# Low-rank parts merged into the gate and up weight tiles, with a new order of the steps

## The edit

The low-rank part of every gate and up tile is multiplied out as well, four products of 128 columns for each tile (64 rows of A's and B's copies, which hold high and low parts), and added to the staged tile by VectorE ahead of the split. All 33 merged tiles are stored, and the second half reads them instead of the original weights. The products with the tokens, their operand and its steps are gone. Even and odd tiles use two PSUM banks from the fourteenth tile on. A staging tile of the first half is free once its store has landed. The scheduler's estimated durations and lags are changed, and its table of priorities has one entry for each kind of step, block and half, in place of some twenty groups; so the order of the steps after attention changes throughout, in the mixer and the fourth block too. Most of the changed estimates and of the new table's 130 entries are left out below.

```diff
...
-        full2, merged_d = (nc.dram_tensor(name, (len(HT), P, D), F32).ap() for name in ("full2", "merged_d"))
+        merged_w = nc.dram_tensor("merged_w", (len(HT), 3, P, D), F32).ap()
+        full2 = nc.dram_tensor("full2", (len(HT), P, D), F32).ap()
...
-            items = [(k, i, j) for k in range(KD) for i, j in COMBOS] + ([None] if s == 1 else [])
-            edge = (0, 5, 9, 13) if s == 1 else (0, 4, 8, 12)
+            items = [(k, i, j) for k in range(KD) for i, j in COMBOS]
+            edge = (0, 4, 8, 12)
...
+        def merged_bank(q):
+            return bank[6 if q > 12 and q % 2 else 5]
+
+        def merged_free(q):
+            if q == 13:
+                return [("xt_lo", 0, NT - 2)]
+            return [("merge", *divmod(q - (2 if q > 14 else 2 if q == 14 else 1), 3))] if q else [("y_wo", FIRST_WO[-1])]
...
-                free = [("w_lo",) + TILES[w - STAGED]] + [("d_keep", TILES[w - STAGED][2])] * (TILES[w - STAGED][3] == 2) if w >= STAGED else []
+                free = [("w_lo",) + TILES[w - STAGED]] + [("d_keep", *TILES[w - STAGED][2:])] * (w < STAGED + 3 * NM) if w >= STAGED else []
                 put("SP", 0.6, "w_in", s, ch, m, c, after=free + ([("q_keep", m, c)] if s == 3 else []), lag=6.0 if s == 1 else 9.0)
                 ready = ("w_in", s, ch, m, c)
-                if c == 2 and s == 1 and ch == 0:
-                    put("PE", 0.4, "merged", m, after=(("side_lo", 2), ("merge", m - 1), ("lora_x", 0)), rank=0)
-                    put("DVE", 0.75, "merge", m, after=(("merged", m), ready))
-                    put("SP", 0.6, "d_keep", m, after=(("merge", m),), lag=5.0)
-                    ready = ("merge", m)
+                if s == 1 and ch == 0:
+                    put("PE", 0.3, "merged", m, c, after=[("side_lo", k) for k in ((2,) if c == 2 else (0, 1))] + merged_free(3 * m + c), rank=0)
+                    put("DVE", 0.75, "merge", m, c, after=(("merged", m, c), ready), rank=1 if c == 2 else 0)
+                    put("SP", 0.6, "d_keep", m, c, after=(("merge", m, c),), lag=5.0)
+                    ready = ("merge", m, c)
                 if c < 2:
...
-                    main(0.235 * len(parts_of(s, part)), "gate_up", s, ch, m, g, part, after=start + [("lora_x", ch)] * (s == 1 and part == 2))
+                    main(0.2285 * len(parts_of(s, part)), "gate_up", s, ch, m, g, part, after=start)
...
-        def lora_tokens(ch):
-            main(2.9, "lora_xa", ch, after=(("side_lo", 0), ("side_lo", 1), *turned_tiles(0, ch), ("merge", NM - 1 if ch else -1)))
-            put("ACT", 0.65, "lora_xh", ch, after=(("lora_xa", ch),) + ((("gate_up", 1, 0, NM - 1, 1, 2),) if ch else ()), rank=0)
-            put("DVE", 1.5, "lora_x", ch, after=(("lora_xh", ch), ("side_lo", 2)), rank=0)
...
-        URGENT = {('boundary', 0, 0): 9, ('boundary', 1, 0): 387, ('boundary', 1, 1): -19, ('boundary', 2, 0): 48, ('boundary', 2, 1): 43, ('boundary', 3, 0): -31,
-                  ('boundary', 3, 1): -139, ('dequant', 0, 0): -9, ('evict', 0, 0): 238, ('ffn', 1, 0): -44, ('ffn', 1, 1): 32, ('ffn', 3, 0): -133,
-                  ('ffn', 3, 1): 43, ('lora', 0, 0): 296, ('mixer', 0, 0): 344, ('mixer', 1, 0): 23, ('weights', 1, 0): -155, ('weights', 1, 1): -54,
-                  ('weights', 3, 0): -86, ('weights', 3, 1): -189}
+        URGENT = {('active', 0): 1850, ('active', 1): 1498, ('affine', 0): 1753, ('affine', 1): 2258, ('bout_hi',): -10, ('bout_lo',): 253,
+                  ('carry',): -292, ('cos_in', 0): 760, ('cos_in', 1): 2061, ('cos_out', 0): 1782, ('cos_out', 1): 2146,
...
+            def merged_kept(q):
+                sp.wait_ge(sem(f"merged_out{q % STAGED}"), 16 * (q // STAGED + 1))
...
-                        if TILES[w - STAGED][0] == 1 and TILES[w - STAGED][1] == 0 and TILES[w - STAGED][3] == 2:
-                            sp.wait_ge(sem(f"d_kept{TILES[w - STAGED][2]}"), 16)
+                        if w < STAGED + 3 * NM:
+                            merged_kept(w - STAGED)
                     if s == 3:
                         kept(sp, m, c)
-                    elif ch and c == 2:
-                        sp.wait_ge(sem(f"d_kept{m}"), 16)
+                    elif ch:
+                        merged_kept(3 * m + c)
                     dst = raw[:, w % STAGED, :]
                     if c < 2:
-                        src = (a["gu_t"][m, c] if s == 1 else full13[m, c].rearrange("p (k h) -> p k h", k=KD))[:, :, 0:n]
+                        src = (a["gu_t"][m, c] if (s, ch) == (1, 0) else (merged_w if s == 1 else full13)[m, c].rearrange("p (k h) -> p k h", k=KD))[:, :, 0:n]
                         dst = dst.rearrange("p (k h) -> p k h", k=KD)[:, :, 0:n]
                     else:
-                        src = (merged_d[m] if s == 1 and ch else a["down_t"][HT[m][0]:HT[m][0] + n] if s == 1 else full2[m])[0:n]
+                        src = (merged_w[m, 2] if s == 1 and ch else a["down_t"][HT[m][0]:HT[m][0] + n] if s == 1 else full2[m])[0:n]
...
-                    m, n = i[0], hid(i[0])
-                    after(sp, e, "merge", m)
-                    sp.dma_start(merged_d[m, 0:n], raw[0:n, TILES.index((1, 0, m, 2)) % STAGED, :]).then_inc(sem(f"d_kept{m}"), 16)
+                    m, c = i
+                    n, q = hid(m), 3 * m + c
+                    after(sp, e, "merge", m, c)
+                    dst, src = merged_w[m, c], raw[:, q % STAGED, :]
+                    if c < 2:
+                        dst, src = (w.rearrange("p (k h) -> p k h", k=KD)[:, :, 0:n] for w in (dst, src))
+                    else:
+                        dst, src = dst[0:n], src[0:n]
+                    sp.dma_start(dst, src).then_inc(sem(f"merged_out{q % STAGED}"), 16)
...
-                        ins = nc.vector.tensor_tensor(lora_a_lo[:, :, :], a_raw[:, :, :], lora_a_hi[:, :, :].bitcast(F32), ALU.subtract)
+                        ins = nc.vector.scalar_tensor_tensor(out=lora_a[:, :], in0=a_hi[:, :].bitcast(F32), scalar=low_rows[:, 1:2],
+                                                             in1=a_raw[:, :], op0=ALU.mult, op1=ALU.add)
...
-                        nc.vector.memset(lora_x[:, :, :].bitcast(F32), 0.0)
...
-                elif what == "lora_x":
-                    after(dve, e, "lora_xh", i[0])
-                    after(dve, e, "side_lo", 2)
-                    if i[0]:
-                        after(dve, e, "gate_up", 1, 0, NM - 1, 1, 2)
-                    for g in range(2):
-                        rows = slice(64 * g, 64 * g + 64)
-                        ins = nc.vector.scalar_tensor_tensor(out=lora_x[rows, g, :], in0=lora_x_hi[rows, :].bitcast(F32), scalar=low_rows[rows, 1:2],
-                                                             in1=bank[5][rows, :], op0=ALU.mult, op1=ALU.add)
-                    ins.then_inc(sem("lora_x"), 1)
                 elif what == "merge":
-                    m, n = i[0], hid(i[0])
-                    w = TILES.index((1, 0, m, 2))
-                    dve.wait_ge(sem(f"raw{w % STAGED}"), 16 * (w // STAGED + 1))
-                    after(dve, e, "merged", m)
-                    nc.vector.tensor_tensor(raw[0:n, w % STAGED, :], raw[0:n, w % STAGED, :], bank[5][0:n, :], ALU.add).then_inc(sem("merge"), 1)
+                    m, c = i
+                    n, q = hid(m), 3 * m + c
+                    dve.wait_ge(sem(f"raw{q % STAGED}"), 16 * (q // STAGED + 1))
+                    after(dve, e, "merged", m, c)
+                    w, low_rank = raw[:, q % STAGED, :], merged_bank(q)
+                    if c < 2:
+                        w, low_rank = (part.rearrange("p (k h) -> p k h", k=KD)[:, :, 0:n] for part in (w, low_rank))
+                    else:
+                        w, low_rank = w[0:n], low_rank[0:n]
+                    nc.vector.tensor_tensor(w, w, low_rank, ALU.add).then_inc(sem("merge"), 1)
...
-                elif what == "lora_xa":
-                    ch = i[0]
-                    for k in range(2):
+                elif what == "merged":
+                    m, c = i
+                    n, q = hid(m), 3 * m + c
+                    hidden, dst = slice(HT[m][0], HT[m][0] + n), merged_bank(q)
+                    for free in merged_free(q):
+                        after(pe, e, *free)
+                    for k in (2,) if c == 2 else (0, 1):
                         after(pe, e, "side_lo", k)
-                    for tile in turned_tiles(0, ch):
-                        after(pe, e, *tile)
-                    if ch:
-                        after(pe, e, "merge", NM - 1)
-                    split_product(bank[5][:, :], lambda i, k: (lora_a_hi, lora_a_lo)[i][:, k, :],
-                                  lambda i, k: XT[i][:, k, ch * 512:ch * 512 + 512], range(KD)).then_inc(sem("lora_xa"), 1)
-                elif what == "merged":
-                    m, n = i[0], hid(i[0])
-                    if m:
-                        after(pe, e, "merge", m - 1)
+                    if c == 2:
```

(56 more changed lines are left out.)

100 lines of the change are left out of this document (58 added, 42 removed).

## The computation

```python
def _matmul_lora(x, w, a, b, scale=1.0):
    out = jnp.einsum('bsd,hd->bsh', x, w)
    out = out + jnp.einsum('bsr,hr->bsh', jnp.einsum('bsd,rd->bsr', x, a), b) * scale
    return out
gate = _matmul_lora(x, gate_w, gate_a, gate_b)      # 512 -> 1376
up = _matmul_lora(x, up_w, up_a, up_b)              # 512 -> 1376
hidden = jax.nn.silu(gate) * up
out = _matmul_lora(hidden, down_w, down_a, down_b)  # 1376 -> 512
...
x = x + _layernorm(_L0_attn_ref(_layernorm(x, axis=-1), ...), axis=-1)
x = x + _layernorm(_L0_ffn_ref(_layernorm(x, axis=-1), ...), axis=-1)
x = x + _layernorm(_L1_attn_ref(_layernorm(x, axis=-1), ...), axis=-1)
x = x + _layernorm(_L1_ffn_ref(_layernorm(x, axis=-1), ...), axis=-1)
```

## The kernel as it stood

| what | value |
|---|---|
| time, median of 3 runs | 773.2 us (773.01 to 778.76) |
| profiled execution, its own time | 767.69 us |
| its span | 765.9 us |
| TensorE (PE) busy | 725.4 us, 95% |
| VectorE (DVE) busy | 522.0 us, 68% |
| ScalarE (ACT) busy | 396.4 us, 52% |
| GpSimd (POOL) busy | 465.8 us, 61% |
| chain that ended last | PE 72%, DVE 9%, POOL 7%, ACT 4%, issue 3%, DMA 3% |
| HBM read, written | 74.58 MB, 27.00 MB |

### One profiled run, no edit

One profiled execution on the slowest core, in us unless ns is written; L12 is line 12 of the kernel. 1 busy time (PEld: TensorE's weight loads), 2 busy tenths in 40 slices (PEclk: granted clock), 3 DMA queues, 4 the chain that ended last, 5 costly groups with the idle time before them and its releaser, 6 DMA issues.

```text
span 765.9 us, 13055 instructions
## 1 busy us (share of the span) xinstructions
PE 725.4 (95%) x4471; PEld 537.7 (70%) x4471; DVE 522.0 (68%) x1138; ACT 396.4 (52%) x698; POOL 465.8 (61%) x677
## 2 busy tenths in 40 slices
PE   8999899999989989989989999999989999999995
PEld 7888455555545677867867877776777777688884
DVE  6986677777757598768658765988976766820115
ACT  5321488888868854534225446435455644543411
POOL 4635434543344336947467867958896885894833
PEclk9999999999989999999999999999999999999998
DMA  9004855566670013756762444535254231242301
GB/s 332 17 1 104 298 173 171 167 192 193 205 283 1 14 43 120 232 166 193 255 188 81 144 130 129 172 103 159 82 158 120 77 91 45 78 149 73 101 1 55
DMA packets 56994, 101.39 MB, mean 132 GB/s; under 512 B 13728, under 2 KB 17312, under 8 KB 55008
## 3 DMA queue, kind: packets, MB, share of 16 engines
q1 hardware_dynamic: 53392, 81.88, 34.8%
q0 software_dynamic: 3072, 18.09, 6.6%
q10 hardware_dynamic: 464, 0.59, 0.3%
HBM read 74.58 MB, written 27.00 MB: 133 GB/s over the span
## 4 chain that ended last, share of the span: by engine, by line
PE 72%; DVE 9%; POOL 7%; ACT 4%; issue 3%; DMA 3%; SPq 1%; DVEq 0%; ACTq 0%; POOLq 0%
PE psum L1718 23%; PE psum L1738 13%; PE psum L1559 7%; PE psum L1838 5%; PE psum L1825 5%; PE psum L1615 4%; PE psum L1529 3%; POOL wgu_lo L888 2%; POOL h_lo L893 2%; PE psum L1769 1%; PE psum L1619 1%; PE psum L1817 1%; PE psum L1761 1%; PE psum L1808 1%; PE psum L1535 1%
## 5 line engine op out<-in xcount | busy, mean ns | idle before, releaser
L1718 PE MATMUL psum<-xt_hi,wgu_hi 128*128 128x512 f32 (+1 forms) x352 | 140.2, 398 | 0.0
L1718 PE MATMUL psum<-xt_hi,wgu_lo 128*128 128x512 f32 (+1 forms) x352 | 138.7, 394 | 0.0
L1718 PE MATMUL psum<-xt_lo,wgu_hi 128*128 128x512 f32 (+1 forms) x352 | 138.1, 392 | 0.0
L888 POOL TENSOR_TENSOR wgu_lo<-raw,wgu_hi 128x512 fp32r<-128x512 f32 (+1 forms) x88 | 117.5, 1339 | 24.9 <-ACT wgu_hi L1068 24.2
L1484 DVE TENSOR_REDUCE negmax<-psum 128x2 f32<-128x512 f32 (+3 forms) x128 | 98.9, 821 | 39.3 <-PE psum L1619 39.0
L938 POOL TENSOR_SCALAR_AFFINE_SELECT probs<-probs 128x256 f32<-128x256 f32 x128 | 52.1, 408 | 98.4 <-ACT probs L1130 97.0
L1130 ACT ACTIVATE probs<-psum 128x1024 f32<-128x1024 f32 (+3 forms) x128 | 87.5, 704 | 23.0 <-PE psum L1825 20.6
L1068 ACT ACTIVATE wgu_hi<-raw 128x512 fp32r<-128x512 f32 (+1 forms) x88 | 54.4, 618 | 68.0 <-PE psum L1718 33.7
L1355 DVE TENSOR_TENSOR hf<-sg,psum 128x512 f32<-128x512 f32 (+1 forms) x44 | 30.0, 683 | 86.4 <-PE psum L1718 59.6
L888 POOL TENSOR_TENSOR wd_lo<-raw,wd_hi 128x512 fp32r<-128x512 f32 (+1 forms) x44 | 61.3, 1400 | 41.6 <-ACT wd_hi L1075 41.6
L1738 PE MATMUL psum<-wd_hi,h_hi 128*128 128x512 f32 (+1 forms) x176 | 73.1, 415 | 5.0 <-POOL h_lo L893 4.5
(11 more groups left out here) (223 smaller groups left out, 1547.1 us busy)
## 6 DMA issues: line engine op xcount, KB each, us to landing
raw<-full SPq DMA_DIRECT2D x60, 256.0 KB, 2.7
raw<-in_gu_t SPq DMA_DIRECT2D x40, 256.0 KB, 3.0
stage_w<-in_w SPq DMA_DIRECT2D x30, 256.0 KB, 3.1
full<-stage_w SPq DMA_DIRECT2D x30, 256.0 KB, 3.1
xt_hi<-turned POOLq DMA_DIRECT2D x7, 1024.0 KB, 5.4
xt_lo<-turned POOLq DMA_DIRECT2D x7, 1024.0 KB, 7.6
turned<-w_hi SPq DMA_DIRECT2D x52, 128.0 KB, 3.3
turned<-w_lo SPq DMA_DIRECT2D x26, 128.0 KB, 2.4
```

Source lines behind the costliest of these rows:

```text
L888: nc.gpsimd.tensor_tensor(lo, src, hi.bitcast(F32), ALU.subtract).then_inc(sem("w_lo"), 1)
L1718: ins = nc.tensor.matmul(bank[q % 3][0:n, :], (wgu_hi, wgu_lo)[hi_w][:, q % 4, k, 0:n], XT[hi_x][:, k, ch * 512:ch * 512 + 512], start=ite ...
```

## Expected

TensorE was taken to bind in the first feed-forward block, busy 85.4 of 90 us. Sum: 773.2 - 8 (net work) - 1.5 (stop) + 2.5 (new stops) - 4 (finer order) = 762 us, range 751 to 774.

## On the chip

The edit cost 2.0% of the run time.

The changed kernel takes 786.3 us (median of 4 runs), the kernel before 773.1 us in the same series: a ratio of 1.0199, 95% interval 1.0150 to 1.0248. It is slower, where 762 us was forecast. Each ratio here compares executions in the faster of the two states in which a kernel can run, so it is not quite the quotient of the medians (1.017 here).

The account below looks back on a forecast made before the run.

Parts of the forecast that it names:

- the 16.9 us: First feed-forward block, TensorE: 24 token products with A 5.4 us, 44 products with B 10.0 us, one stop 1.5 us removed.
- a gain of 4: Whole second part: its finer order may win back a few gaps of the later stages; 4 us counted.
- The added products: First feed-forward block, TensorE: 22 gate and up tiles, four products of 128 columns each, 0.4 us a tile, 9 us.
- Two to 3 us of new stops: First half: weight chain one product and addition longer, staging tile held until its store lands; 2 to 3 us charged.
- the stop of 1.5 us: TensorE ahead of the first down merge, which waits for the tokens' operand: this 1.5 us stop goes.
- the net of 8 us: First feed-forward block: TensorE work removed, 16.9 us, less 9 us added; about 8 us less.
- The way to a slower time that the prediction named: First half's DMA and VectorE crowded, splits late, mixer's steps moved badly: 1 us per tile, 784 us; slower by over 1% 0.11.

## Review

### Why the prediction was wrong

The forecast was 762 us, 11 us faster; the kernel takes 786.3 us, 13 us slower, with a ratio of 1.020 (1.015 to 1.025). The main cause is a trade that was sized wrong on both sides: the short products of each merge take 0.80 us where 0.4 was assumed, and 7.7 of the 16.9 us that they replace could not be won. With them came a disturbed order of steps, which cost 9 us where a gain of 4 had been counted. The traces of both kernels are cut at four events: the attention's last product with V, the last down product of the first feed-forward half, the first product of the fourth block, and the first of its second half. The three stretches between them became 9.9 us (140.2 to 150.1), 4.1 us (136.8 to 140.9) and 5.1 us (127.4 to 132.5) longer, and the one behind them stayed at 99.2 us. These traces put the kernels somewhat further apart than the medians do, and the first stretch varies by some 2 us from one execution to another.

**The added products: the term that was mis-sized most.** The four products of 128 columns that multiply out the low-rank part of one gate or up tile were put at 0.4 us, from four transposes of that width; 22 sets, 9 us. Measured in place, where TensorE ran at full clock, they take 0.80 us, 17.6 us in all. They use 64 of the 128 rows and stand between products of 128 rows. With one 64-row product of 512 columns instead of four a set still took 0.63 us; with the same four products over 128 rows, zeros in the other half, it took 0.45 us. So 0.35 us of each set is the change between heights, not the arithmetic. The transposes that the price was read from are of 128 rows: the width was matched and the height not. The last 0.05 us is how they were counted: from start to start the transposes take 0.36 us, but the product behind them is late too, and with it they take 0.45. With the sets over 128 rows the first stretch took 143.7 us against 150.1, part of which may be the clock (0.98 against 0.95); the whole kernel took 783.4 us, a ratio of 1.0176 (1.0119 to 1.0232), which the noise does not separate from the changed kernel's.

**The removed products: 16.9 us were counted, 9.2 could count.** The products that form the low-rank parts from the tokens had the right size, 0.227 us each. But one group of twelve token products with A (2.7 us) and 22 of the 44 products with B (5.0 us) lie between the first half's last down product and the fourth block. In this stretch the mixer's first half, a serial chain through VectorE, ScalarE, GpSimd and TensorE, has to finish before the fourth block can start, and it takes about as long as TensorE's products there. In the kernel before the chain's last step ended at 539.00 us and the fourth block began at 539.27 us, right behind the last down product, so TensorE looked 96% busy (131.7 of 136.8 us) and yet was not alone in setting the length. Leaving out the second half's 22 products with B alone changed the time by a factor of 0.9996 (0.9970 to 1.0022). With all token products and products with B gone and no merges in their place, in the old order, that stretch stayed at 136.4 us, TensorE's idle time in it grew from 5.1 to 10.0 us, and the stretch ahead of it fell by 10.7 us. Of the forecast gain 7.7 us were never to be had.

**The stops and the sum.** Two to 3 us of new stops were charged, and they did not come. In the first stretch TensorE stood idle 11.6 us before and 8.8 us after, 2.9 us less, of which the removed stop is 1.5; its waits for the tiles' additions fell from 4.6 to 2.3 us. What rose is its busy time, by 12.8 us (128.59 to 141.34). The sets less the removed products are 17.6 - 7.7 = 9.9 of these; the other 2.9 us go with a lower clock, 0.95 against 0.99, an estimate that the kernel before bears out, as the same products took 2.9 us more there in an execution with 0.96. Whether the change lowers the clock stays open: with the old scheduler's numbers the first stretch was as long (150.8 us) at 0.98. The sum also took the stop of 1.5 us off twice, once within the net of 8 us and once by itself; without that it gives 763.7 us.

**The new order: a gain of 4 us was counted, a loss of 9 us came.** In the two stretches behind the first half nothing is merged, and they grew from 136.8 to 140.9 us and from 127.4 to 132.5 us; the last, from which the gain was read, stayed at 99.2 us. The new priorities are not at fault by themselves: with the old estimates and priorities the merge gave 140.6 and 132.9 us, and a ratio of 1.020 as well. Nor is the merge's traffic: with the merges and their stores in, but every other step in the order of the kernel before, the stretches were 136.3 and 127.4 us. What cost the 9 us is that the scheduler, given other work to place, arranges the mixer's steps otherwise than in the order of before. In the changed kernel the main products of the second half end behind 537.1 us, the mixer's tail is then alone on the critical path until 559.5 us, and TensorE, waiting step by step, is granted 0.61 of its full clock there. What part of the 22 us the clock makes stays open: filling the waits with unread products raised it to 0.71 only, and the gap became 3.4 us longer.

**The way to a slower time that the prediction named.** It had stores and additions crowd VectorE and the DMA engines, the splits of most tiles come late, and the new order move the mixer's dependent steps badly, and it put 1 us on each of the 22 tiles: 784 us, near the measured time. The crowding is not in the trace: from 300 to 390 us VectorE was busy 68.2 us against 65.4, the DMA engines moved 226 GB/s against 210, and TensorE had 87.6 of 90 us. The mixer's steps did move badly, for the 9 us above. That the number came close is luck: it was 1 us of waiting for each tile, and what each tile cost was TensorE's own time.

**What was not shown.** The kept order did not make the whole kernel faster (787.4 us), since that run put all merges through one bank and its first stretch took 160.3 us, with 8.1 us of stops ahead of the down weights' merges and a clock of 0.94. So no run shows the merge with a good order and full-height products at once, and that the merge could then pay is not shown.

### What to carry to other kernels

Before an engine's saving is counted, find what else must finish at the end of the stretch in which it lies: where a serial chain ends together with the busiest engine, little of the saving can be won, however busy the engine looks (here at most 1.6 of 5.0 us, at 96% busy). Price a new product from a row of the same height as well as the same width, standing among the same neighbours, and count up to the second product behind it. And where a list scheduler orders the work, a change of the work is a change of the whole order; replaying the old order with the new steps put in shows which of the two the time comes from.

### What the runs showed of the hardware

A product over 64 rows between products over 128 rows was dear whatever its width: one of 512 columns took 0.63 us in the stream, one of 128 rows and 512 columns 0.24 us; four of 128 columns took 0.80 us over 64 rows and 0.45 us over 128, all at full clock. The Trainium skill, page "TensorEngine Tiling (Array Packing)", section "Key Properties", says that changing the tiling mode drains TensorE. This case's traces agree as far as they go, with 0.35 to 0.39 us for going to 64 rows and back; they show the time lost and not the drain itself.
